# Routed experts in blocks of 384 slots in place of 512

## The edit

A block of the routed experts has three tiles of 128 slots (`RT`, `RB`), and the number of blocks is worked out anew; buffers, counts and waits follow. The shared expert keeps blocks of 512. The weight loads of SyncE are unrolled.

```diff
-NRB = TOPK * NT // BT + E - 1
+RT = 3
+RB = RT * P
+NRB = (TOPK * B * S - E) // RB + E
+NFIT = (B * S + RB - 1) // RB
...
-        counts = sb("counts", [P, NT // BT])
+        counts = sb("counts", [P, NFIT])
...
-        self.lin = sb("lin", [P, 2, BLK])
-        self.g = sb("g", [P, BLK])
+        self.lin = sb("lin", [P, 2, blk])
+        self.g = sb("g", [P, blk])
...
-        self.p1 = [ps(f"p1_{h}", [P, BLK]) for h in range(2)]
-        self.p3 = [ps(f"p3_{h}", [P, BLK]) for h in range(2)]
-        self.p_y = ps("p_y", [P, BT, D])
+        self.p1 = [ps(f"p1_{h}", [P, blk]) for h in range(2)]
+        self.p3 = [ps(f"p3_{h}", [P, blk]) for h in range(2)]
+        self.p_y = ps("p_y", [P, tiles, D])
...
-    for t in range(BT):
+    for t in range(u.tiles):
         hi, lo = u.hid_hi[:, j, t * P:(t + 1) * P], u.hid_lo[:, j, t * P:(t + 1) * P]
...
-        u = ExpertBuffers(nc, ctx, "_r")
+        u = ExpertBuffers(nc, ctx, "_r", RT)
...
-                with sp.Fori(2, NRB, 1) as n:
+                for n in range(2, NRB):
                     load_w13(n)
                     load_w2(n)
...
-                    for t in range(BT):
+                    for t in range(RT):
                         pool.indirect_dma_start(x_in[:, n % 2, t], None, scratch["xn"],
...
-                    for t in range(BT):
+                    for t in range(RT):
                         dve.tensor_tensor(y_out[:, parity, t:t + 1], u.p_y[:, t:t + 1], b2[:, ds(n % 2, 1)], ALU.add).then_inc(s.out, 1)
```

More of the change, by code:

```diff
@@ L823, in __init__ @@
         self.pair = sb("choice_pair", [P, TOPK, NT, 2], U32)
-        self.token = sb("slot_token", [P, NRB * BT, 2], U32)
+        self.token = sb("slot_token", [P, NRB * RT, 2], U32)
         self.slot = sb("choice_slot", [P, TOPK, NT], U32)
@@ L861, in gate_stage @@
         slots = sb("slots", [P, E, NT])
-        fits = sb("fits", [P, E, NT // BT])
+        fits = sb("fits", [P, E, NFIT])
         blocks = sb("blocks", [P, E])
@@ L1039, in _ @@
                                              total[:].rearrange("p e t -> p (e t)"), initial=0.0, op0=ALU.mult, op1=ALU.add))
-                chain(dve.tensor_tensor(fits[:], upto[:, :, NT - 1:NT].to_broadcast([P, E, NT // BT]),
-                                        counts[:, :].unsqueeze(1).to_broadcast([P, E, NT // BT]), ALU.is_gt))
+                chain(dve.tensor_tensor(fits[:], upto[:, :, NT - 1:NT].to_broadcast([P, E, NFIT]),
+                                        counts[:, :].unsqueeze(1).to_broadcast([P, E, NFIT]), ALU.is_gt))
                 chain(dve.tensor_reduce(blocks[:, :], fits[:], AX.X, ALU.add))
@@ L1048, in _ @@
                 chain(dve.tensor_scalar(route.expert[:, :], expert_f[:, :], -1.0, None, ALU.add))
-                chain(dve.tensor_scalar(last[:, :], base[:, :], float(BLK), -1.0, ALU.mult, ALU.add))
+                chain(dve.tensor_scalar(last[:, :], base[:, :], float(RB), -1.0, ALU.mult, ALU.add))
                 chain(dve.tensor_tensor(upto[:], upto[:], total[:], ALU.subtract))
@@ L1064, with __init__ @@
 class ExpertBuffers:
-    def __init__(self, nc, ctx, tag):
+    def __init__(self, nc, ctx, tag, tiles):
+        self.tiles, blk = tiles, tiles * P
         def sb(name, shape, dt=F32):
@@ L1077, in __init__ @@
         self.w2_lo = sb("w2_lo", [P, NJ, D], F32R)
-        self.lin = sb("lin", [P, 2, BLK])
-        self.g = sb("g", [P, BLK])
[L1080 to L1085, removed]
-        self.p1 = [ps(f"p1_{h}", [P, BLK]) for h in range(2)]
-        self.p3 = [ps(f"p3_{h}", [P, BLK]) for h in range(2)]
-        self.p_y = ps("p_y", [P, BT, D])
+        self.lin = sb("lin", [P, 2, blk])
+        self.g = sb("g", [P, blk])
+        self.li = sb("li", [P, blk])
+        self.sg = sb("sg", [P, blk])
+        self.gl = sb("gl", [P, blk])
+        self.hid = sb("hid", [P, 2, blk])
+        self.hid_hi = sb("hid_hi", [P, NJ, blk], F32R)
+        self.hid_lo = sb("hid_lo", [P, NJ, blk], F32R)
+        self.p1 = [ps(f"p1_{h}", [P, blk]) for h in range(2)]
+        self.p3 = [ps(f"p3_{h}", [P, blk]) for h in range(2)]
+        self.p_y = ps("p_y", [P, tiles, D])
 class ExpertSems:
@@ L1121, in pe_down @@
     if j == 0 and not first:
-        pe.wait_ge(s.out, BT * n)
+        pe.wait_ge(s.out, u.tiles * n)
     if j == 0 and splits is not None:
         pe.wait_ge(s.c2, splits)
-    for t in range(BT):
+    for t in range(u.tiles):
         hi, lo = u.hid_hi[:, j, t * P:(t + 1) * P], u.hid_lo[:, j, t * P:(t + 1) * P]
@@ L1205, in shared_expert_stage @@
         sem = stage_semaphores(nc, ctx)
-        u = ExpertBuffers(nc, ctx, "_s")
+        u = ExpertBuffers(nc, ctx, "_s", BT)
         s = ExpertSems(sem, "_s")
@@ L1329, in routed_experts_stage @@
         b2 = sb("b2", [P, 2, D])
[L1330 to L1334, removed]
+        x_in = sb("x_in", [P, 2, RT, D])
+        x_hi = sb("xs_hi", [P, KT, 2, RB], F32R)
+        x_lo = sb("xs_lo", [P, KT, 2, RB], F32R)
+        y_out = sb("y_out", [P, 2, RT, D])
+        p_t = [ctx.enter_context(nc.psum_tensor(f"p_t_r{k}", [P, RB], F32)) for k in range(KT)]
         weight = route.token[:].bitcast(F32)
@@ L1366, in load_w2 @@
                         sp.wait_ge(s.st, 2 * NJ * (n - 1) + 1)
-                    if not isinstance(n, int):
-                        sp.wait_ge(s.out, BT * (n - 1))
+                    if n >= 2:
+                        sp.wait_ge(s.out, RT * (n - 1))
                     sp.dma_start(w2_raw[:], a["w2"][ds(e * P, P), :].rearrange("p (j d) -> p j d", j=NJ)).then_inc(s_r2, 16)
@@ L1387, in gather @@
                         pool.wait_ge(s_tr, KT * (n - 1))
-                    for t in range(BT):
+                    for t in range(RT):
                         pool.indirect_dma_start(x_in[:, n % 2, t], None, scratch["xn"],
-                                                bass.IndirectOffsetOnAxis(ap=route.token[:, BT * n + t, 0:1], axis=0)).then_inc(s_x[n % 2], 16)
+                                                bass.IndirectOffsetOnAxis(ap=route.token[:, RT * n + t, 0:1], axis=0)).then_inc(s_x[n % 2], 16)
                 def add_rows(n):
-                    pool.wait_ge(s_ys, BT * (n + 1))
+                    pool.wait_ge(s_ys, RT * (n + 1))
                     if n:
-                        pool.wait_ge(s_y, 16 * BT * n)
-                    for t in range(BT):
-                        pool.indirect_dma_start(scratch["h_acc"], bass.IndirectOffsetOnAxis(ap=route.token[:, BT * n + t, 0:1], axis=0),
+                        pool.wait_ge(s_y, 16 * RT * n)
+                    for t in range(RT):
+                        pool.indirect_dma_start(scratch["h_acc"], bass.IndirectOffsetOnAxis(ap=route.token[:, RT * n + t, 0:1], axis=0),
                                                 y_out[:, n % 2, t], None, compute_op=ALU.add).then_inc(s_y, 16)
@@ L1405, in _ @@
                     add_rows(n)
-                pool.wait_ge(s_y, 16 * BT * NRB)
+                pool.wait_ge(s_y, 16 * RT * NRB)
             @block.tensor
@@ L1413, in transposes @@
                 def transposes(n, parity, first=False):
-                    pe.wait_ge(s_x[parity], 8 * BT * (n - parity + 2))
+                    pe.wait_ge(s_x[parity], 8 * RT * (n - parity + 2))
                     if not first:
@@ L1458, in weighted @@
                 def weighted(n):
-                    for t in range(BT):
+                    for t in range(RT):
                         tile = y_out[:, ds(n % 2, 1), t]
-                        act.wait_ge(s.out, BT * n + t + 1)
-                        act.activation(tile, tile, ACT.Copy, scale=weight[:, ds(BT * n + t, 1), 1]).then_inc(s_ys, 1)
+                        act.wait_ge(s.out, RT * n + t + 1)
+                        act.activation(tile, tile, ACT.Copy, scale=weight[:, ds(RT * n + t, 1), 1]).then_inc(s_ys, 1)
                 def body(n, first=False, second=False, last=False):
@@ L1503, in results @@
                     if not isinstance(n, int) or n > 1:
-                        dve.wait_ge(s_y, 16 * BT * (n - 1))
-                    for t in range(BT):
+                        dve.wait_ge(s_y, 16 * RT * (n - 1))
+                    for t in range(RT):
                         dve.tensor_tensor(y_out[:, parity, t:t + 1], u.p_y[:, t:t + 1], b2[:, ds(n % 2, 1)], ALU.add).then_inc(s.out, 1)
@@ L2628, in layout @@
     a["b13"] = np.stack([b1, b3], axis=-1).transpose(0, 2, 1, 3, 4).reshape((E + 1) * P, -1)
-    a["counts"] = np.broadcast_to(np.arange(NT // BT, dtype=np.float32) * BLK, (P, NT // BT))
+    a["counts"] = np.broadcast_to(np.arange(NFIT, dtype=np.float32) * RB, (P, NFIT))
     a["numbers"] = np.broadcast_to(np.arange(NRB, dtype=np.float32), (P, NRB))
@@ L2632, in layout @@
     a["token_ids"] = (np.arange(NT, dtype=np.uint32)[None, :] * P + p[:, None]).astype(np.uint32)
-    spare = np.tile(NTOK + np.arange(BLK), NRB).astype(np.uint32)
+    spare = np.tile(NTOK + np.arange(RB), NRB).astype(np.uint32)
```

(2 more changed lines are left out.)

## The program it belongs to

```python
def swiglu(x):
    g, l = jnp.minimum(x[..., ::2], 7.0), jnp.clip(x[..., 1::2], -7.0, 7.0)
    return g * jax.nn.sigmoid(1.702 * g) * (l + 1.0)
scores = jax.nn.softmax(xt @ gate_w.T, axis=-1)
_, idx = jax.lax.top_k(scores + gate_b, 2)
weights = jnp.take_along_axis(scores, idx, axis=-1)
comb = (weights[..., None] * jax.nn.one_hot(idx, 8)).sum(1)
# for each expert e of 8 (256 -> 2 x 512 -> 256):
h = swiglu((xt @ w1[e] + b1[e]) * (xt @ w3[e] + b3[e]))
routed += comb[:, e:e+1] * (h @ w2[e] + b2[e])
```

## Where the time went without the edit

| | |
|---|---|
| time, median of 3 runs | 2341.29 us (2341.26 to 2343.06) |
| the profiled execution: its time / its span | 2341.36 us / 2339.5 us |
| routed blocks, GpSimd gathers, GpSimd scatters | 23, 92, 92 |
| 1150 to 1300 us (routed experts): VectorE busy | 125.67 us of 150 |
| the same stretch: ScalarE / GpSimd busy | 83.32 / 55.01 us of 150 |
| the same stretch: granted TensorE clock | 1.00 |
| first and last split of a piece of w13, VectorE | 785.3 and 1463.0 us |

### Profiler output for the unedited kernel

The page is one execution under the profiler, slowest core; times in us unless marked ns, Lnnn a source line. Parts: engine busy times, 40 slices in busy tenths (PEclk is TensorE's granted clock), DMA queues, the critical chain, the costliest instruction groups (busy, mean ns, idle before and its releaser), DMA issues. The chain is left out here.

```text
span 2339.5 us, 29966 instructions
## 1 busy us (share of the span) xinstructions
PE 1688.8 (72%) x8740; PEld 1430.4 (61%) x8740; DVE 1810.2 (77%) x3233; ACT 1054.1 (45%) x1673; POOL 738.3 (32%) x535
## 2 busy tenths in 40 slices
PE   0056674618999699999999999446657189993876
PEld 0045553617888588888888888335546178783665
DVE  8938999545776588888888888479999567776887
ACT  0027664313333355555555555235555455542554
POOL 0304444006400223333333333224344133331554
PEclk9986776558999799999999999668778599996999
DMA  4220000210200444444455444400000100001001
GB/s 128 109 83 1 0 0 0 76 39 10 29 18 18 149 113 123 129 124 122 125 130 130 128 124 95 98 11 0 0 0 0 41 1 0 0 0 37 19 18 37
DMA packets 88125, 132.48 MB, mean 57 GB/s; under 512 B 26225, under 2 KB 67697, under 8 KB 86913
## 3 DMA queue, kind: packets, MB, share of 16 engines
q1 hardware_dynamic: 68352, 107.57, 14.9%
q0 software_dynamic: 19712, 24.20, 5.9%
HBM read 101.78 MB, written 30.04 MB: 56 GB/s over the span
## 5 line engine op out<-in xcount | busy, mean ns | idle before, releaser
L100 PE MATMUL p_r<-xs_hi,w_hi_r 128*128 128x512 f32 x736 | 295.6, 402 | 28.2 <-DVE g_r L1181 25.2
L102 PE MATMUL p_r<-xs_hi,w_lo_r 128*128 128x512 f32 x736 | 291.8, 396 | 0.0
L101 PE MATMUL p_r<-xs_lo,w_hi_r 128*128 128x512 f32 x736 | 291.4, 396 | 0.0
L1397 POOL DMA_INDIRECT h_acc<-y_out,slot_token x92 | 145.1, 1577 | 436.4 <-ACT y_out L1462 415.4
L100 PEld LDWEIGHTS p_r<-xs_hi,w_hi_r 128*128 128x128 f32 x736 | 139.5, 189 | 61.4 <-DVE g_r L1181 28.0
L1389 POOL DMA_INDIRECT x_in<-token_rows,slot_token x92 | 114.2, 1241 | 180.1 <-POOLq L1204 150.1
L102 PEld LDWEIGHTS p_r<-xs_hi,w_lo_r 128*128 128x128 f32 x736 | 139.2, 189 | 32.5
L101 PEld LDWEIGHTS p_r<-xs_lo,w_hi_r 128*128 128x128 f32 x736 | 139.6, 190 | 28.7
L1157 ACT ACTIVATE lin_r<-p_r,b 128x512 f32<-128x512 f32 x184 | 124.4, 676 | 46.4 <-PE p_r L102 41.6
L1166 ACT ACTIVATE sg_r<-g_r 128x512 f32<-128x512 f32 x92 | 58.2, 633 | 182.5 <-DVE g_r L1183 182.5
L100 PE MATMUL p_s<-x_hi,w_hi_s 128*128 (+1 forms) x256 | 103.0, 402 | 42.3 <-PEq L1216 42.3
(11 more groups left out here) (407 smaller groups left out, 5643.0 us busy)
## 6 DMA issues: line engine op xcount, KB each, us to landing
w_raw<-in_w SPq DMA_DIRECT2D x115, 512.0 KB, 3.6
h<-in_x SPq DMA_DIRECT2D x4, 1024.0 KB, 8.0
h_rows<-h SPq DMA_DIRECT2D x4, 1024.0 KB, 3.9
h<-h_rows SPq DMA_DIRECT2D x4, 1024.0 KB, 5.3
token_rows<-xn_rows SPq DMA_DIRECT2D x8, 512.0 KB, 3.0
h_acc<-h SPq DMA_DIRECT2D x8, 512.0 KB, 2.9
h<-h_acc SPq DMA_DIRECT2D x8, 512.0 KB, 8.8
out_h<-h SPq DMA_DIRECT2D x8, 512.0 KB, 2.9
```

The lines of the kernel that those rows point to most:

```text
L100: pe.matmul(out, w_hi, m_hi, start=(first and k == 0), stop=False)
L101: pe.matmul(out, w_hi, m_lo, start=False, stop=False)
L102: mm = pe.matmul(out, w_lo, m_hi, start=False, stop=(last and k == n - 1))
L1397: pool.indirect_dma_start(scratch["h_acc"], bass.IndirectOffsetOnAxis(ap=route.token[:, BT * n + t, 0:1], axis=0), y_out[:, n % 2, t], Non ...
```

## A guess before measuring

TensorE and VectorE were taken to share the limit: VectorE's 21.2 us plus waits made 24.2 us a block, 29 blocks 702 us against 690, some 2 us back at the ends, so 2352 us, between 2334 and 2374.

## On the chip

The edit cost 2.6% of the run time.

The kernel with blocks of 384 slots takes 2401.91 us (2399.74 to 2404.06, 4 runs) against 2341.28 us before: 1.0257 of the time, 95% interval 1.024 to 1.0275, or 60.6 us more. That is the forecast direction, at almost six times the forecast size (2352 us, 10.7 us more), and outside the range of 2334 to 2374 us.

The account below looks back on a forecast made before the run.

Parts of the forecast that it names:

- TensorE's work follows the columns: Routed experts, TensorE: matmuls and transposes of a 384-slot block take about 22 us; over 29 blocks that alone saves some 20 us.
- The 28.5 us that I put down for 512 slots: TensorE's matmuls of 512 and 256 columns with eight transposes make about 28.5 us of a routed-expert block before the change.
- VectorE's work falls by 3.9 us a block: Routed experts, VectorE: smaller operations save about 3.9 us of 25.1 us a block, leaving 21.2 us; five weight pieces stay whole.
- The results: VectorE in a routed-expert block: one result fewer, saving 0.4 us.
- the limits: VectorE in a routed-expert block: eight limit operations, each losing half of 0.13 us.
- The waits for `lin` shrink from 4.4 us to about 3.0 us a block: VectorE's 4.4 us of waits: the part before `li` shrinks to about 2.4 us, a little of that for TensorE stays.
- The part before `li`: VectorE's wait through its own chain (g, its limit, ScalarE's sigmoid, second `lin`): 2.7 us, shrinking to about 2.4 us.
- The sum of 24.2 us a block: Routed experts: VectorE's 21.2 us plus remaining waits make 24.2 us a block; 29 blocks take 702 us against 690.
- the stage's ends: Ends of the routed-expert stage, with three gathers ahead and three scatters behind: some 2 us come back.
- The way to the other side: Waits for `lin` shrink with TensorE's shorter halves: 23.3 us a block, time 2325 us; chance of faster by over 0.2%: 0.17.

## Looking back

### Why the direction was right and the size was not

The main cause of the 60.6 us is that VectorE, not TensorE, sets the pace of a block of 384 slots, and that much of its chain comes once per block whatever its size: five weight pieces of 1.2 us, a fixed part in every instruction, the gaps and most of the waits for ScalarE. A block fell from 30.39 to 26.37 us, by 13%, while the number of blocks grew by 26%. On a straight line through the two blocks some 14 of the 26.37 us don't depend on the slots (an estimate). That VectorE's work would not shrink in step with the block was forecast; how little the whole block would was not. The proof of the cause is the sign: with VectorE's weight pieces cut to 32 columns in every block but the first, in both kernels, and all else left in place (the unrolled weight loads of the 384-slot kernel too), blocks of 384 took 2274.28 us and blocks of 512 took 2311.92 us, so that small blocks won by 37.6 us where they lose 60.6 us with the whole pieces.

Step by step:

- *TensorE's work follows the columns, about 22 us a block, so it alone would save some 20 us.* Right in kind, and somewhat small: with VectorE's weight pieces cut a block took 21.85 us, against 28.92 us at 512 slots, and 29 of the one are 31 us less than 23 of the other. The 28.5 us that I put down for 512 slots is less than its own terms, as 96 x 0.24 + 48 x 0.12 is 28.8 us without the transposes.
- *VectorE's work falls by 3.9 us a block.* Near: it fell by 3.60 us, from 25.43 to 21.83. The results (0.33 us in place of 0.4) and the limits, the clamps of `g` and `li` (0.37 us in place of 0.53 for eight of them), gave less. An instruction of 384 elements took 559 ns, as expected. The Trainium skill, page "VectorE: DVE Perf Modes", section on the TRN2 errata, puts an fp32 `tensor_tensor` add of N columns at (N + 151) / 0.96 ns, a fixed part and a part that grows with the columns. That makes, as an estimate, 691, 557 and 1224 ns for 512, 384 and 1024. The traces agree within 2%: the product that gives `hid`, a `tensor_tensor` too, took 692 ns at 512 and 566 ns at 384, and the split of a weight piece 1218 ns.
- *The waits for `lin` shrink from 4.4 us to about 3.0 us a block.* This step failed, and it is the largest term of the miss: they stayed at 4.00 us. The part before `li` did go from 2.7 to 2.4 us, as expected. But I took the one wait of 1.7 us before `g` for a wait for TensorE, which would nearly vanish as TensorE's halves got shorter. It was a loop between VectorE and ScalarE: ScalarE's copy of the next block's first weight piece waits for VectorE's last split of this block, and the `lin` that VectorE needs next stands behind that copy in ScalarE's order. VectorE so waits for the copy, 1.05 us at either block size, and for the `lin` behind it, which fell from 0.67 to 0.57 us; the wait only went to 1.60 us. When the copy waited for its own piece alone, it was gone: the changed kernel fell from 2401.91 to 2353.35 us, and a block by 1.70 us.
- *The sum of 24.2 us a block.* It also dropped the 0.54 us of small gaps, which were the difference between 29.5 us of work and waits and the block that I read, and began 0.3 us too low. The count of weight pieces in 150 us gave 30.0 us for a block where two like instructions stand 30.39 us apart. Together: 24.2 + 1.0 (wait) + 0.54 (gaps) + 0.33 (start) + 0.3 (saving) = 26.4 us, which is the 26.37 us measured. An error of 2.2 us a block, 29 times, is 63 us; the 0.4 us by which the old block was also read too low, 23 times, takes 9 us back; four blocks in which TensorE's granted clock stood at 0.50 for over 6 us were 1.1 us longer each, 5 us together; and the stage's ends gave, by difference, 10 us in place of 2. That is the 50 us by which the time missed.
- *The way to the other side, at 23.3 us a block.* Its mechanism, waits that shrink with TensorE's halves, does not occur: the wait before `g` wasn't TensorE's, and of the 4.4 us only 0.4 went.

The part of that loop in the loss is limited: with ScalarE's copy waiting for its own piece alone in both kernels, small blocks were still 41.0 us slower (2353.35 against 2312.37 us), although the 512-slot kernel gained less by it, as TensorE's 28.9 us a block then set its pace. The wait adds to the loss but is not its main cause. How the rest divides between the weight pieces and the fixed part of the other instructions was not separated by a run.

### What to carry to other kernels

Before a block is made smaller to pad less, split each engine's time in a block into what follows the size and what comes once per block, waits and gaps included, and compare the new block with the old stage's time over the new number of blocks; here it had to reach 24.1 us and reached 26.37. When a wait names the engine that released it, follow that engine one step back: `lin` was late because of the instruction ahead of it in ScalarE's order, not because of its own input. A semaphore wait that asks for more than it needs is worth checking in both versions: letting ScalarE's copy of a weight piece wait for VectorE's split of that piece, instead of all four of the block, made the kernel before 1.3% faster (2312.37 against 2343.73 us).

### What was not expected of the hardware

Matmuls of 384 columns ran without a loss against 512: with VectorE's weight pieces cut to 32 columns TensorE, busy throughout, spent 21.85 us on a block of 384 slots and 28.92 us on one of 512, 0.0569 and 0.0565 us a slot, although the loads of w1 and w3 came a third more often per column and all weight loads together, at 384, filled the whole of each window of 50 us (50.00 us, against 42.6 at 512).

VectorE's limit operations are uneven: most of 384 elements took 0.36 us, but some 0.47 to 0.61 us, so that the mean of those on `li`, 401 ns, is hardly under the 428 ns that they took with 512 elements. No run told what they meet.
